# Weighted sums of two graph layers: fp32 rows and one-hot matrices in place of three bf16 parts

**Trace summary.** How to read it: one execution, slowest core, us unless ns; L and a number is a source line. 1 busy time by engine, 2 the same in 40 slices (tenths; PEclk the granted TensorE clock), 3 DMA queues, 4 the chain that set the end, 5 groups by cost and what they waited for, 6 DMA issues and landing times. The chain is left out here.

```text
span 6993.8 us, 108716 instructions
## 1 busy us (share of the span) xinstructions
PE 3427.8 (49%) x33505; PEld 2686.3 (38%) x33640; DVE 3226.7 (46%) x6523; ACT 1340.9 (19%) x3067; POOL 4547.2 (65%) x4437
## 2 busy tenths in 40 slices
PE   0222222599999767754444444233333344444376
PEld 0222221355555466643344333222222333333365
DVE  6100000477777788885666666232344422222244
ACT  0000000122222145533444332000000122222100
POOL 4677777677777445537777772777777477777600
PEclk9999999555555555555555556666656677777788
DMA  5222221344444434423322323222211222222265
GB/s 100 83 81 80 84 79 56 115 129 131 129 125 132 111 123 138 138 78 75 76 74 74 74 74 92 61 52 52 51 48 48 51 74 76 73 74 77 74 161 138
DMA packets 343925, 622.99 MB, mean 89 GB/s; under 512 B 78949, under 2 KB 234503, under 8 KB 323760
## 3 DMA queue, kind: packets, MB, share of 16 engines
q1 hardware_dynamic: 198076, 331.89, 15.0%
q0 software_dynamic: 135616, 233.91, 14.6%
q10 hardware_dynamic: 10164, 56.28, 2.0%
HBM read 398.59 MB, written 225.12 MB: 89 GB/s over the span
## 5 line engine op out<-in xcount | busy, mean ns | idle before, releaser
L462 POOL DMA_INDIRECT ring<-node_rows,idx_ring x1664 | 1693.7, 1018 | 624.7 <-issue 521.5
L462 POOL DMA_INDIRECT ring<-rel_rows,idx_ring x832 | 818.2, 983 | 382.4 <-issue 381.2
L488 POOL DMA_INDIRECT messages<-ring,idx_ring x832 | 826.3, 993 | 326.7 <-issue 325.7
L1570 PE MATMUL PS<-ring,ohf 128*128 128x128 f32 x3328 | 598.9, 346 | 877.0 <-DMA ring<-rel_rows,idx_ring 699.7
L445 POOL DMA_INDIRECT records<-ring,idx_ring x832 | 809.3, 973 | 303.1 <-issue 262.6
L1570 PEld LDWEIGHTS PS<-ring,ohf 128*128 128x128 f32 x3328 | 538.6, 250 | 937.7 <-issue 931.0
L686 DVE TENSOR_REDUCE hbuf<-PS 128x1024 f32 (+1 forms) x416 | 505.4, 1223 | 167.2 <-PE PS L1449 138.3
L1362 PE MATMUL PS<-wea,scaled 128*128 128x8 f32 x832 | 186.0, 362 | 774.0 <-DVE ring L618 774.0
L838 DVE TENSOR_SCALAR ohf<-iota,rec 128x128 f32<-128x128 f32 x832 | 237.2, 366 | 709.9 <-PE PS L1570 700.8
L1449 PE MATMUL PS<-apartT,ohT 48*128 48x128 bf16 x3328 | 503.9, 305 | 55.3 <-issue 54.4
L1362 PEld LDWEIGHTS PS<-wea,scaled 128*128 128x128 f32 x832 | 181.3, 330 | 794.2 <-issue 731.7
(11 more groups left out here) (258 smaller groups left out, 7010.2 us busy)
## 6 DMA issues: line engine op xcount, KB each, us to landing
arena<-hotT_rows SPq DMA_DIRECT2D x156, 512.0 KB, 3.7
edge_rows<-ring SPq DMA_DIRECT2D x52, 1056.0 KB
ring<-edge_rows SPq DMA_DIRECT2D x52, 1056.0 KB, 4.9
messages<-att ACTq DMA_DIRECT2D x52, 1032.0 KB, 8.9
ring<-messages SPq DMA_DIRECT2D x52, 1032.0 KB, 5.7
ring<-node_rows,idx_ring POOLq DMA_INDIRECT x1664
hotT_rows<-arena SPq DMA_DIRECT2D x52, 512.0 KB, 3.0
arena<-in_edge_attr_dram SPq DMA_DIRECT2D x52, 492.0 KB
```

The source lines that it names most:

```text
L462: pool.indirect_dma_start(out=ring[:, h, t, 0:w], out_offset=None, in_=table, in_offset=bass.IndirectOffsetOnAxis(ap=idx_ring[:, h, t:t + ...
L488: pool.indirect_dma_start(out=messages[:, :], out_offset=bass.IndirectOffsetOnAxis(ap=idx_ring[:, h, t:t + 1], axis=0), in_=ring[:, h, t, ...
L1570: last = pe.matmul(PS[:, bass.ds(blocks[t] * D, D)], ohf[:, q % 2, t, :], ring[:, h, q * GT + t, 0:D], start=False, stop=True, skip_group_ ...
```

**Starting point.**

| | before |
|---|---|
| time, median of 3 runs | 7005.23 us (7004.22 to 7005.53) |
| span of the profiled execution | 6993.8 us |
| TensorE busy | 3427.8 us (49%), weight loads 2686.3 us |
| VectorE busy | 3226.7 us (46%) |
| ScalarE busy | 1340.9 us (19%) |
| GpSimd busy | 4547.2 us (65%) |

**Task.**

```python
h_src = (x @ W.T).reshape(N, 4, 32)[src]
...
w = exp(att - m[tgt]) / denom[tgt]
h_prime = segment_sum(w[:, :, None] * h_src, tgt)
...
x = layernorm(x + h_prime)
```

**Modification.** The bf16 parts, their copies and subtractions are gone. The one-hot matrix is built in fp32, in buffers that held parts, and each tile has one fp32 product for the channels and one for the weights. In layer 0 the sum of a group follows its look-up two groups later in place of four; in layer 1 the one-hot matrices are built between the steps that find the maximum.

```diff
+        def hotf(q):
+            return (ohf, scaled)[q // 2][:, q % 2, :, :]
...
-                    def rest(n, h, q, i, first):
-                        v = vals[:, q, :, 0:D + 2 * H]
-                        pool.wait_ge(sem("part0_0"), n + 1)
-                        pool.tensor_tensor(v, v, parts[q][:, 0, :, 0:D + 2 * H], ALU.subtract).then_inc(sem("rest0"), 1)
...
-                def last_part(n, q, early):
-                    dve.wait_ge(sem(f"part1_{L}"), n + 1)
-                    nc.vector.tensor_tensor(parts[q][:, 2, :, 0:w], vals[:, q, :, 0:w], parts[q][:, 1, :, 0:w], ALU.subtract)
+                def hot(n, q, early):
                     if not early:
                         dve.wait_ge(sem(f"acc{L}"), n - 3)
                     nc.vector.tensor_tensor(
-                        hot4(q).rearrange("p (t c) -> p t c", c=P), iota_b[:, :].unsqueeze(1).to_broadcast([P, GT, P]),
-                        rec[:, bass.ds(n * GT, GT), F_DLOC:F_DLOC + 1].to_broadcast([P, GT, P]), ALU.is_equal).then_inc(sem(f"parts_made{L}"), 1)
+                        hotf(q), iota[:, :].unsqueeze(1).to_broadcast([P, GT, P]),
+                        rec[:, bass.ds(n * GT, GT), F_DLOC:F_DLOC + 1].to_broadcast([P, GT, P]), ALU.is_equal)
...
-                part0(1, n, 0, start)
-                part0(1, n + 1, 1, start)
-                part1(1, n, 0)
                 if not start:
                     act.wait_ge(sem("acc1"), n)
...
-                    pe.wait_ge(sem(f"parts_made{L}"), n + 1)
+                    pe.wait_ge(sem(f"weighted{L}"), n + 1)
                     blocks = blocks_of(n, blk_dst)
                     for t in range(GT):
-                        hot = hot4(q)[:, t * P:t * P + P]
-                        for k in range(3):
-                            pe.matmul(PS[:, bass.ds(blocks[t] * D, D)], hot, parts[q][:, k, t, 0:D],
-                                      start=False, stop=True, skip_group_check=True)
-                        for k in range(3):
-                            m = ns + 1 if L == 0 and k == 0 else ns
-                            last = pe.matmul(PS[:, bass.ds(blocks[t] * NS + SUM0, m)], hot, parts[q][:, k, t, D:D + m],
-                                             start=False, stop=True, skip_group_check=True)
+                        hot = hotf(q)[:, t, :]
+                        pe.matmul(PS[:, bass.ds(blocks[t] * D, D)], hot, vals[:, q, t, 0:D],
+                                  start=False, stop=True, skip_group_check=True)
+                        last = pe.matmul(PS[:, bass.ds(blocks[t] * NS + SUM0, ns)], hot, vals[:, q, t, D:D + ns],
+                                         start=False, stop=True, skip_group_check=True)
                     last.then_inc(sem(f"acc{L}"), 1)
```

More of the change, by code:

```diff
@@ L249, in gnn_resnorm_kernel @@
         vals = arena[:, o:o + GPH * GT * VW].rearrange("p (a t c) -> p a t c", a=GPH, c=VW)
[L250 to L255, removed]
+        assert GPH * GT * VW <= T * H
+        def hotf(q):
+            return (ohf, scaled)[q // 2][:, q % 2, :, :]
         tab_T = ohf[:, :, :, :].rearrange("p a t c -> p (a t c)")[:, 0:H * P]
@@ L470, in _ @@
                 gather(L, node_rows[:, :], RW, "scored0" if L == 0 else "weighted1")
-                if L == 0:
-                    def rest(n, h, q, i, first):
-                        v = vals[:, q, :, 0:D + 2 * H]
-                        pool.wait_ge(sem("part0_0"), n + 1)
-                        pool.tensor_tensor(v, v, parts[q][:, 0, :, 0:D + 2 * H], ALU.subtract).then_inc(sem("rest0"), 1)
-                    ring_steps(pool, rest)
             for j in range(XB):
@@ L738, in maxima @@
                 split(tab_w, [tab_t[:, :, k, :] for k in range(3)])
-                for a in parts:
-                    nc.vector.memset(a[:, 0, :, VW - 1:VW], 1.0)
+                nc.vector.memset(vals[:, :, :, VW - 1:VW], 1.0)
                 nc.vector.memset(small[:, 11, 2:3], 0.0).then_inc(sem("tab_split"), 1)
@@ L790, in weigh @@
             def weigh(L):
-                w = D + (2 * H if L == 0 else H)
                 def scale(n, h, q, i):
@@ L804, in scale @@
                         vals[:, q, :, D:D + H].unsqueeze(3).to_broadcast([P, GT, H, HD]), ALU.mult).then_inc(sem(f"weighted{L}"), 1)
-                def rest(n, q):
-                    dve.wait_ge(sem(f"part0_{L}"), n + 1)
-                    nc.vector.tensor_tensor(vals[:, q, :, 0:w], vals[:, q, :, 0:w], parts[q][:, 0, :, 0:w], ALU.subtract).then_inc(sem(f"rest{L}"), 1)
-                def last_part(n, q, early):
-                    dve.wait_ge(sem(f"part1_{L}"), n + 1)
-                    nc.vector.tensor_tensor(parts[q][:, 2, :, 0:w], vals[:, q, :, 0:w], parts[q][:, 1, :, 0:w], ALU.subtract)
+                def hot(n, q, early):
                     if not early:
@@ L826, in body @@
                                                 ALU.subtract).then_inc(sem("shifted"), 1)
+                    hot(n, q, start)
                     if not (start and q < 1):
                         scale(n - 1, *before(h, q), i)
-                    if not (start and q < 3):
-                        last_part(n - 3, before(h, q, 3)[1], first and GPH * h + q < 7)
                 def weigh_norms(n, h, q, i, first):
@@ L880, in half_body @@
                         half_scores(m, h, i)
-                        if not start:
-                            rest(n - 1, 3)
+                        hot(n, 0, start)
                         over_lanes(m)
-                        if not start:
-                            last_part(n - 1, 3, first)
+                        hot(n + 1, 1, start)
                         running_max(m)
                         scale(n, h, 0, i)
-                        scale(n + 1, h, 1, i)
-                        rest(n, 0)
                         if not start:
                             rescale(m)
-                        last_part(n, 0, start)
-                        rest(n + 1, 1)
+                        scale(n + 1, h, 1, i)
+                        hot(n + 2, 2, start)
                         scale(n + 2, h, 2, i)
-                        last_part(n + 1, 1, start)
-                        rest(n + 2, 2)
+                        hot(n + 3, 3, start)
                         scale(n + 3, h, 3, i)
-                        last_part(n + 2, 2, start)
                 if L == 2:
@@ L906, in weigh @@
                     loop(dve, RINGS, half_body)
-                    rest(LASTG, GPH - 1)
-                    last_part(LASTG, GPH - 1, False)
                     return
@@ L911, in weigh @@
                 scale(LASTG, 1, GPH - 1, RINGS - 1)
-                for k in range(2, -1, -1):
-                    last_part(LASTG - k, GPH - 1 - k, False)
             def norm(L):
@@ L1204, in gather_loop @@
                     keep(LASTG, 1)
[L1205 to L1220, removed]
             def weigh_half(m, h, start):
                 n = GPH * m
-                if not start:
-                    part1(1, n - 1, GPH - 1)
                 act.wait_ge(sem("max_ready"), m + 1)
@@ L1231, in weigh_half @@
                     if not start:
-                        act.wait_ge(sem("parts_made1"), n + q - 3)
+                        act.wait_ge(sem("acc1"), n + q - 3)
                     act.activation(vals[:, q, :, D:D + H], att_h[:, h, q * GT:q * GT + GT, :], ACT.Exp, bias=small[:, 5, 2:3])\
                         .then_inc(sem("weights_made1"), 1)
-                part0(1, n, 0, start)
-                part0(1, n + 1, 1, start)
-                part1(1, n, 0)
                 if not start:
                     act.wait_ge(sem("acc1"), n)
+                    act.wait_ge(sem("factor_made"), m + 1)
                     act.activation(PS[:, CUT:SUM0 + NB * NS], PS[:, CUT:SUM0 + NB * NS], ACT.Copy, scale=small[:, 5, 5:6])\
                         .then_inc(sem("rescaled_a"), 1)
[L1242 to L1245, removed]
             def weights():
@@ L1254, in body @@
                     if not start:
-                        act.wait_ge(sem("parts_made0"), n - 3)
+                        act.wait_ge(sem("acc0"), n - 3)
                     act.wait_ge(sem("shifted"), n + 1)
@@ L1259, in body @@
                                    ACT.Exp, scale=-1.0).then_inc(sem("weights_made0"), 1)
[L1260 to L1263, removed]
                 ring_steps(act, body)
-                part0(0, LASTG, GPH - 1, False)
-                part1(0, LASTG - 1, GPH - 2)
-                part1(0, LASTG, GPH - 1)
             def std(L):
@@ L1291, in _ @@
             gather_loop(1)
-            act.wait_ge(sem("parts_made1"), T // GT)
+            act.wait_ge(sem("acc1"), T // GT)
             act.dma_start(w_rel, W_rel.rearrange("r i o -> i r o")).then_inc(sem("rel_loaded"), 16)
@@ L1485, in weighted_sums @@
             def weighted_sums(L):
-                ns = 2 * H if L == 0 else H
+                ns = NS if L == 0 else H
                 def add(n, q):
```

(20 more changed lines are left out.)

**Estimate beforehand.** TensorE was taken to bound layer 0 at half clock, with layer 1 close under its old time: 7005 + 268 (layer 0) - 36 (layer 1) = about 7240 us, range 6950 to 7330.

**Outcome.** New time over old: 1.0177, so slower.

The changed kernel takes 7120.83 us (median of 4 runs, 7118.29 to 7128.12) against 7004.73 us before on the same chip: a ratio of 1.0177, with a 95% interval of 1.0165 to 1.0189. It is slower by about 116 us.

What follows compares the result with a forecast made beforehand.

Steps and rivals of the forecast that it cites:

- The mechanism: Layer 0: VectorE, relieved of subtractions and copies, is no limit any more; TensorE takes over, 4.15 us a group against 2.86.
- The price of a record: TensorE at 1.2 GHz: about 0.23 us a record, eight columns hardly cheaper than 128; 16 records a group, 3.7 us.
- The look-up: Layer 0, TensorE: 0.46 us a group, added to 3.7 us of records to give 4.15 us.
- The 2.86 us of before: Layer 0 before the change: time of a group, from 35 GpSimd subtractions, one a group, in 100 us.
- the forecast's +268 us: Layer 0: 208 groups x (4.15 - 2.86) us are added to the kernel.
- Layer 1: Gathers have less to contend with; a half falls from 21.46 to about 20.7 us, 52 x -0.7 = about -36 us.
- a path of TensorE of 20.7 us: Layer 1, one half: 64 records at 14.7 us, plus the hand-over of the maximum and the rescaling (2.22 us).
- The danger that was named: Clock rises from 0.50 to 0.91: record 0.142 us, layer 0 2.7 us a group, kernel about 6920 us; held less likely.

**Why the prediction was right, and which of its terms were off.**

The forecast was 7240 us, slower, because TensorE would become the limit of layer 0; measured were 7120.8 us. The direction was right and the size was about twice too large: 116 us were added where 235 us were forecast. If 2% is the line between the same and slower, a ratio of 1.0177 is the same, to which the forecast gave 0.05, and to slower 0.73.

**The mechanism held.** The forecast was that VectorE would be relieved in layer 0 and that TensorE would take the pace over at half clock, with narrow products paid almost like wide ones. The main cause of the loss is just this: the fp32 products make TensorE the pace of layer 0, at a granted clock of 0.50 (1.2 GHz). The sums of a group of four tiles were 24 bf16 records in 1.62 us; they are now 16 fp32 records at 0.2135 us, 3.42 us, and with the look-up the group takes 3.745 us. Before, with VectorE as the limit, it took 2.92 us. Over 208 groups layer 0 goes from 607.5 to 778.9 us, +171.4 us, with TensorE and its weight loads busy for all of the time. With the product for the weights left out of layer 0 the layer fell to 390.3 us, and with the change made in layer 1 alone the kernel was faster than before (6952.4 against 6995.6 us, a ratio of 0.9939 with a 95% interval of 0.9923 to 0.9956): the loss lies in layer 0, in its products.

**The price of a record was too high.** The forecast took 0.23 us for a record, from a burst of 16 after an idle time (3.77 us) and from short bursts with eight columns (0.22 us a record). In an unbroken stream the record takes 0.2135 us, which is 0.26 us a group. The burst of 16 lasts 0.35 us more than its records in a stream, and a burst of 8 at the same clock, in the kernel without the narrow product, 0.36 us more (2.07 us): that much belongs to a burst and not to a record. The bursts with eight columns lay in a stretch whose granted clock reads 1.00, so they give no price for 0.50; that their 0.22 us came so near was luck.

**The look-up was counted in full, and the group of before as too short.** Its 12 products were added as 0.46 us, and they lengthen a group by 0.32 us (3.745 - 3.42), since they overlap with their neighbours. The 2.86 us of before came from counting subtractions in 100 us; the stage's length, its start and end included, gives 2.92. With the price of the record these make layer 0's +171 us out of the forecast's +268 us, 97 of the 119 us by which the forecast was too high. Layer 1 adds 9 us, and some 10 us are the distance of the profiled execution of before, from which the stages are read, to the median that the forecast started from.

**Layer 1 came out near, in part by luck.** The forecast was -36 us: it named the gathers as the pace of today and said that they would have less to contend with, but it took the size, 0.7 us a half (16 tiles), from a path of TensorE of 20.7 us. Records and rescaling made 16.9 us of that path; for the other 3.8 us, the hand-over of the maximum, it gave no price. Measured were -45.3 us, 0.87 us a half, and TensorE is busy for only 79 of 100 us there. What shrank is the gathers: one fell from 1031 to 973 ns, and 832 of them at 58 ns are 48 us. With subtractions of the removed shapes put back on VectorE, whose results nobody read, a gather took 995 ns and 24.5 us came back, so about half of the gain comes from taking this work off VectorE; the other half is open. The Trainium skill's page "SBUF — State Buffer" (section "SBUF: two separate sides") says that a VectorE operation with two inputs in SBUF and a GpSimd operation that reads SBUF exclude each other from a shared pair of ports. The subtractions have two inputs in SBUF and the gathers take their indices from there, so the 995 ns agree in direction; the runs do not show by what path.

**The danger that was named is real, and its condition was met in two experiments.** The forecast named a rising clock as the strongest way to a faster kernel, and held that the clock would stay at half, since half of the records stream only a few columns and it had been at half before. In the change it did: 0.50 in every stretch of 100 us that lies wholly in layer 0's sums, with TensorE busy for all of each. With the narrow product replaced by one of 128 columns, which adds up the rows once more in place of the weights, the clock went to 1.00 early in the layer and stayed, a group took 2.32 us, and layer 0 482.4 us, 125 us less than before the change. The kernel took 6824.6 us in its one run, faster than the 6995.6 us of before; with the narrow product simply left out (one run, 6734.5 us) the clock rose as well. So as many products at the full clock took less than the bf16 parts had, and the narrow second product cost the change twice: its records take what wide ones take, and with it the clock stayed down. A kernel that gets the sums of the weights from wide products was not run. The page "TensorE: Matmul & The Clock Gate" of the Trainium skill (section "What's actually happening") says that "the default state is throttled, and activity releases the throttle". Here TensorE's records follow each other without a gap for about 770 us and the clock stays at 0.50; where the sentence and the run differ, the run decides.

**What to carry to other kernels.**

Before three bf16 products are exchanged for one fp32 product, ask which engine is the limit, and count records, not columns: here, at half clock, an fp32 product of 9 columns took the time of one of 128. Where an engine takes over the pace, take its price from an unbroken stream, not from short bursts. And when the clock stands at half although TensorE is busy throughout, try wider products: here 128 columns in place of 9 made the layer faster, although the added columns were not needed.

**What the runs showed of the hardware that had not been expected.**

- The same number of fp32 products with more columns ran faster: 482.4 us for layer 0 with 128 columns in the second product, 778.9 us with 9. At half clock both take 0.21 us a record; at the full one the wide record takes 0.11 us.
- A weight load of fp32 does not get cheaper with the product behind it: from 2500 to 3000 us of the change one took 328 ns ahead of a product of 128 columns and 333 ns ahead of one of 9. The weight loads are busy for 100 of 100 us, while in the bf16 kernel they were for 70, at 120 and 134 ns each, although the sums of a group needed 24 loads in place of 16. The page "TensorE: Matmul & The Clock Gate" of the Trainium skill (section "Weight-path perf modes — Fast Weight Load (FWL) and DoubleRow") says that the fast way of loading weights is not on for fp32; the two stretches agree with it. Whether the loads set the price of a record was not tried.
- A granted clock of 1.00 beside rare, short bursts is no promise of fast records. Between 600 and 700 us of the kernel before the clock reads 1.00, and 80 fp32 records with eight columns took 17.9 us, 0.22 us each, as long as in layer 0 at 0.50. Whether the reading or the start of a burst is the reason was not tried.
- VectorE's limit of before was in part GpSimd's doing, as far as the traces tell. In layer 0 (2500 to 3000 us) one scaling of 128x512 took 1223 ns on VectorE before, while GpSimd ran its subtractions, and 685 ns in the change, where GpSimd has none; in layer 1 of before, beside gathers, it took 696 ns. Moving the subtractions alone was not tried.
